# Two layer norms applied on POOL instead of VectorE in a fused transformer block

## What was changed

POOL gets `ln_apply`: x minus the mean as one instruction over 128x512, and the product with the reciprocal deviation as a second. In the paired iterations it stands where `rest_for_norm` stood for norm 0 and norm 2, and VectorE's `ln1_norm(a + 1)` and `ln_norm(2, s, x2, h3)` are gone. Norm 1, the norms of the filling iterations and the first norm 2 of iteration 3 stay as they were. `Since` is a semaphore counted from a later first batch.

```diff
+class Since:
+    def __init__(self, signal, first):
+        self.sem, self.of, self.first = signal.sem, signal, first
+
+    def at(self, batch, count=None):
+
+        return self.of.at(batch - self.first, count)
...
+        less_mean = [Since(sig("less_mean0"), 4), None, Since(sig("less_mean2"), 2)]
...
+            def ln_apply(n, j, src, dst, taken):
+
+                _, mom, _, rs = stats[n]
+                hold(pool, taken, j - 1)
+                pool.tensor_tensor(dst[:, :, :], src[:, :, :], mom[:, 0, :].unsqueeze(2).to_broadcast([P, NC, D]),
+                                   ALU.subtract).then_inc(less_mean[n].sem, 1)
+                hold(pool, rstd[n], j)
+                hold(pool, less_mean[n], j)
+                pool.tensor_tensor(dst[:, :, :], dst[:, :, :], rs[:, :].unsqueeze(2).to_broadcast([P, NC, D]),
+                                   ALU.mult).then_inc(ln[n].sem, NC)
...
                 if there(a + 1):
                     rsqrt_var(0, a + 1)
-                    rest_for_norm(0, a + 1)
+                    ln_apply(0, a + 1, xa, h1, h1_T)
                 if A:
                     q_hats(a, 0)
...
                     square(f2, e)
-                rest_for_norm(2, s)
+                ln_apply(2, s, x2, h3, h3_T)
                 if A:
                     q_hats(a, 3)
...
                     sums_of(a, 0)
-                if there(a + 1):
-                    ln1_norm(a + 1)
                 if E:
                     c_norm(s)
...
                     relu(f2, e, 7)
-                ln_norm(2, s, x2, h3)
                 if A:
                     sums_of(a, 3)
```

## What the kernel has to compute

```python
def _layernorm(x, axis=-1, eps=1e-05):
    m = jnp.mean(x, axis=axis, keepdims=True)
    v = jnp.var(x, axis=axis, keepdims=True)
    return (x - m) / jnp.sqrt(v + eps)

# attention A: 16 heads of 64; q = softmax(q * SCALE, -1), k = softmax(k, -2), out = (k^T v) applied to q, w_out, b_out
# ffn: token shift mix, sigmoid(r) * (relu(k)^2 @ W_v)
# attention B: 16 heads of 8 with rotary tables, softmax over 512 keys, W_O
x = x + _L0_attn_a_ref(_layernorm(x, axis=-1), L0_attn_a_w_qkv, L0_attn_a_w_out, L0_attn_a_b_out)
x = x + _L0_ffn_ref(_layernorm(x, axis=-1), L0_ffn_W_r, L0_ffn_W_k, L0_ffn_W_v, L0_ffn_mu_r, L0_ffn_mu_k)
x = x + _L0_attn_b_ref(_layernorm(x, axis=-1), L0_attn_b_W_Q, L0_attn_b_W_K, L0_attn_b_W_V, L0_attn_b_W_O)
x = x + _L0_ffn_ref(_layernorm(x, axis=-1), L0_ffn_W_r, L0_ffn_W_k, L0_ffn_W_v, L0_ffn_mu_r, L0_ffn_mu_k)
```

## The kernel as it stood

| what | value |
|---|---|
| time, median of 3 runs (lowest to highest) | 1005.83 us (1004.83 to 1007.34) |
| the profiled execution: its time, its span | 1004.03 us, 1002.2 us |
| PE busy | 915.6 us (91%) |
| PE weight loads busy | 532.2 us (53%) |
| DVE busy | 651.2 us (65%) |
| ACT busy | 674.6 us (67%) |
| POOL busy | 505.9 us (50%) |
| chain that ended last, by engine | PE 64%, DVE 14%, ACT 13%, issue 5% |
| DVE L926, h1 from xa, 128x128, mean of one | 328 ns |
| DVE L926, h3 from x2, 128x128, mean of one | 497 ns |
| DVE L1101, quotient cT, 13 times: shortest, median, longest | 691, 2836, 2858 ns |

### Its profile

The page is one execution under the profiler, slowest core; times in us unless marked ns, Lnnn a source line. Parts: engine busy times, 40 slices in busy tenths (PEclk is TensorE's granted clock), DMA queues, the critical chain, the costliest instruction groups (busy, mean ns, idle before and its releaser), DMA issues.

```text
span 1002.2 us, 24337 instructions
## 1 busy us (share of the span) xinstructions
PE 915.6 (91%) x9807; PEld 532.2 (53%) x9807; DVE 651.2 (65%) x1542; ACT 674.6 (67%) x671; POOL 505.9 (50%) x346
## 2 busy tenths in 40 slices
PE   4987989999999999999999999999999998797973
PEld 3775545555555555555555555555555555332322
DVE  4777656668586777668586777668586565635233
ACT  4465677777777777777777777777777777665860
POOL 3758284645566475545566475545566464405000
PEclk9999999999999999999999999999999999998995
DMA  5013243233241423233241423233232323123210
GB/s 165 23 33 103 60 126 90 90 98 115 62 132 52 137 66 98 94 98 115 61 130 54 137 66 101 91 96 116 61 118 57 127 67 121 50 72 99 71 31 16
DMA packets 68669, 87.64 MB, mean 87 GB/s; under 512 B 13633, under 2 KB 40130, under 8 KB 68546
## 3 DMA queue, kind: packets, MB, share of 16 engines
q1 hardware_dynamic: 68546, 85.96, 28.4%
HBM read 16.19 MB, written 20.97 MB: 37 GB/s over the span
## 4 chain that ended last, share of the span: by engine, by line
PE 64%; DVE 14%; ACT 13%; issue 5%; SPq 2%; POOL 1%; DMA 1%; ACTq 0%; DVEq 0%
PE PS L1607 17%; PE PS L1563 9%; PE PS L1407 8%; ACT work L704 6%; PE PS L1409 5%; PE PS L1408 5%; PE PS L1475 5%; PE PS L1521 4%; ACT work_b L704 3%; DVE cT L1099 3%; PE PS L1515 3%; DVE cT L1101 3%; PE PS L1402 2%; PE PS L1504 2%; PE PS L1580 1%
## 5 line engine op out<-in xcount | busy, mean ns | idle before, releaser
L704 ACT ACTIVATE work<-PS 128x2048 f32<-128x2048 f32 x150 | 281.6, 1877 | 53.7 <-PE PS L1563 53.7
L694 ACT ACTIVATE work<-PS 128x512 f32<-128x512 f32 x256 | 152.5, 599 | 175.3 <-PE PS L1409 173.5
L454 POOL TENSOR_TENSOR rs<-ve,half_neg 128x4 f32<-128x4 f32 x64 | 64.8, 1012 | 335.7 <-DVE ve L919 335.7
L1607 PE MATMUL PS<-work,v 128*32 128x512 f32 x1368 | 175.1, 604 | 0.5 <-ACT work L711 0.5
L467 POOL TENSOR_TENSOR work<-work,q_rcp 128x1024 f32<-128x1024 f32 x64 | 122.3, 1911 | 96.4 <-DVE q_rcp L971 59.0
L704 ACT ACTIVATE work_b<-PS 128x2048 f32<-128x2048 f32 x74 | 138.9, 1877 | 24.1 <-PE PS L1563 23.9
L1407 PE MATMUL PS<-wqk,h1h 128*128 128x512 f32 x256 | 124.9, 488 | 5.7 <-issue 2.6
L1563 PE MATMUL PS<-q_st,k_st 32*128 32x512 f32 x896 | 113.8, 496 | 17.6 <-ACT work L704 7.8
L1409 PE MATMUL PS<-wqk,h1l 128*128 128x512 f32 x256 | 101.5, 396 | 0.0
L1408 PE MATMUL PS<-wqk,h1h 128*128 128x512 f32 x256 | 101.2, 395 | 0.0
L1029 DVE SCALAR_TENSOR_TENSOR gated<-gate,PS 128x512 f32<-128x512 f32 x32 | 22.0, 688 | 110.5 <-PE PS L1528 110.5
(11 more groups left out here) (166 smaller groups left out, 1670.6 us busy)
## 6 DMA issues: line engine op xcount, KB each, us to landing
qkv_scratch<-qkv_sb SPq DMA_DIRECT2D x16, 768.0 KB, 4.6
rot<-qkv_sb SPq DMA_DIRECT2D x32, 256.0 KB, 2.4
k_st<-qk_hi SPq DMA_DIRECT2D x128, 64.0 KB, 2.1
q_st<-qk_hi SPq DMA_DIRECT2D x128, 64.0 KB, 2.1
k_st<-qk_lo SPq DMA_DIRECT2D x128, 64.0 KB, 2.1
q_st<-qk_lo SPq DMA_DIRECT2D x128, 64.0 KB, 2.1
parted<-U SPq DMA_DIRECT2D x52, 128.0 KB, 2.9
xa<-in_attn_a_x SPq DMA_DIRECT2D x16, 256.0 KB, 3.3
```

What stands on the lines that cost most here:

```text
L454: pool.tensor_tensor(rs[:, :], ve[:, :], half_neg[:, :], ALU.pow).then_inc(rstd[n].sem, 1)
L694: act.activation((EQ, EK)[r // 2][c % 2][:, (r % 2) * 512:(r % 2) * 512 + 512], PS[:, bank, :], ACT.Exp)\
L704: act.activation(probs_of(z, b, n), PS[:, 0:4, :], ACT.Exp).then_inc(z["s_exp"].sem, 1)
L1607: mm = pe.matmul(PS[32 * h:32 * h + 32, 6, :], v_flat[p][:, kc, at:at + 32], probs_of(z, b, n)[:, h, :], start=(n % 8 == 0), stop=(n % 8 = ...
```

## Forecast, written ahead of the run

The prediction took TensorE as the bound, its matmul chunks alternating with ScalarE's exponentials, 56.4 us per paired iteration. Saving 0.32 us in 11 iterations, 3.5 us, with nothing from VectorE's relief or the second norm, gave 1002.3 us, range 999.5 to 1008.5.

## Measured

Run time stayed within half a per cent, down by 0.44%.

| | before | after |
|---|---|---|
| time, median (lowest to highest) | 1004.97 us (1004.33 to 1007.34) | 1001.20 us (999.88 to 1002.70) |
| ratio, 95% interval | | 0.9956, 0.9942 to 0.9970 |
| the profiled execution: time, span | 1004.03, 1002.2 us | 1002.70, 1000.9 us |

The changed kernel is faster by 3.8 us by the medians. In a second measurement it stood at 0.9975 of the kernel before, interval 0.9953 to 0.9998: a smaller gain, just outside the first interval, though the two intervals overlap. The profiled execution of the changed kernel is the slowest of those behind its median, so the spans differ by only 1.3 us.

What follows compares the result with a forecast made beforehand.

Steps and rivals of the forecast that it cites:

- Taking the eight instructions off VectorE gives nothing by itself: VectorE's normalising instructions, about 1.1 us and 1.75 us an iteration: VectorE is idle before most of what TensorE waits for.
- h1 and h3 come later and have time to spare: Norm results from POOL: h1 about 0.9 us later, read some 16 us later; h3 about 1.4 us later, 3 us spare.
- The quotient asks first and gets its turn before the rope sum: POOL's rope work starts 0.8 us later; VectorE's quotient waits only for POOL's product, ending near 568.9 instead of 570.5.
- The rival that rested on that: POOL keeps its turn between product and sum; quotient and M_sb 0.8 us later, 11 times: 1014.6 us; slower overall 0.18.
- What TensorE gets back passes on to the end: ScalarE has idle time there, so TensorE's 0.32 us in each of 11 iterations shortens the whole kernel by 3.5 us.
- 0.32 us in 11 iterations: TensorE, M's matmuls to the scores behind attn_out: 3.46 us instead of 3.78 us where both norms are, 3.5 us altogether.

## Review

### Why the prediction was right: a turn on VectorE, not less work

The prediction was 1002.3 us, range 999.5 to 1008.5, with faster the likeliest; measured were 1001.2 us and, again, 1002.0 us.

**The main cause.** POOL begins its rope instructions 0.8 us later, because two instructions of 1.04 us stand where it had rested 1.4 us. VectorE's quotient cT, over two SBUF tiles (0.69 us when alone), used to start 0.1 us behind a POOL instruction of 2.38 us and ended 0.55 us behind that one's end, 2.84 us in all. Now it waits only for the rest of an earlier one and lasts 1.18 us. The copy of M_sb, a small matrix that TensorE multiplies with next, stands three instructions behind the quotient and is no longer late: TensorE's weight loads waited for it ten times, 4.9 us in all, in ten iterations of the kernel before, and never in the changed one. An iteration takes 56.09 us instead of 56.39 us, in ten iterations. One spare POOL instruction of 0.56 us in the otherwise unchanged kernel gave the same 0.3 us an iteration (ratio 0.9982, 0.9964 to 1.0000). Copying M_sb two instructions earlier, with the quotient as long as ever, gave it as well (0.9975, 0.9955 to 0.9995). With both norms on POOL and POOL delayed by 1.5 us more, the quotient took 2.7 us, the ten waits for M_sb were back (3.5 us), and the kernel was back at 1.0000 (0.9978 to 1.0021) of the time before.

**"Taking the eight instructions off VectorE gives nothing by itself": held.** With the norm ahead of attention B's projections alone on POOL, 1.75 us an iteration off VectorE, the kernel was not faster (ratio 1.0029, 1.0010 to 1.0048), and eight of ten iterations kept their long quotient. With the other norm, the one ahead of attention A, alone on POOL, 1.06 us off VectorE, nine iterations took as little time as with both (504.51 and 504.61 to 504.78 us, against 507.47 us before).

**"h1 and h3 come later and have time to spare": held.** These are the results of the two norms, ahead of attention A and of attention B. In the trace after, h1 is done at 560.94 us and h3 at 602.13 us; TensorE begins to transpose them at 576.57 and 605.57 us, 15.6 and 3.4 us later. No wait of TensorE for either norm appears.

**"The quotient asks first and gets its turn before the rope sum": held.** The rope sum is the last of POOL's three rope instructions. Forecast was an end of the quotient 1.6 us earlier; against the start of TensorE's matmuls that make M_sb it ends 1.65 us earlier. POOL kept no turn across the gap of about 0.08 us between the end of its product (567.48 us) and its sum (567.56 us). The rival that rested on that, in which the quotient ends 0.8 us later and the kernel takes 1014.6 us, is refuted for this gap. By the Trainium skill's page "SBUF — State Buffer", section "SBUF: two separate sides", a VectorE instruction with two SBUF inputs and a GpSimd instruction that reads SBUF share an exclusive lock, which the one that starts first holds for its whole instruction while the other is blocked. The trace agrees: the quotient takes 0.69 us alone and up to 2.86 us when second, POOL's sum 2.38 us alone and up to 2.89 us when second.

**"What TensorE gets back passes on to the end": held.** It gets back 0.31 us between the start of the matmuls that make M_sb and the next scores (3.47 us instead of 3.78 us), and the whole iteration is 0.30 us shorter.

**The size: 0.32 us in 11 iterations was the forecast, 0.30 us in ten is what the traces show.** That the time measured came so near the 1002.3 us forecast is in part luck. Two of the thirteen quotients had been short before, in iteration 4 (0.77 us) and in iteration 15 (0.69 us); only the second had been taken into account. That it could become long was not. Iteration 15 is a toss-up. There POOL's product of the sine starts when a DMA has landed, and the quotient and the rope sum ask within 0.1 us of each other. In one execution of the changed kernel POOL was first, here POOL and then VectorE,

```profile
791.17 2.38 POOL L501 TENSOR_TENSOR mask_cos<-mask_cos,rot 128x1024 f32<-128x1024 f32 x1
...
791.28 2.82 DVE L1124 TENSOR_TENSOR cT<-parted,cT 128x512 f32<-128x512 f32 x1
```

and in another, of the same kernel, VectorE was:

```profile
791.16 2.87 POOL L501 TENSOR_TENSOR mask_cos<-mask_cos,rot 128x1024 f32<-128x1024 f32 x1
...
791.11 0.69 DVE L1124 TENSOR_TENSOR cT<-parted,cT 128x512 f32<-128x512 f32 x1
```

That iteration took 56.56 us with the long quotient and 56.15 us with the short one. From M_sb's copy in iteration 3 to that in iteration 16 the kernel before took 731.05 us and the two executions of the changed one 728.38 and 727.81 us. So the traces account for 2.7 to 3.2 us. The first measurement, 3.8 us by the medians, has an interval of 3.0 to 5.8 us; the second, 3.1 us by the medians, has one of 0.2 to 4.7 us. Nothing beside the turn is needed for the second, and what is above 3.2 us in the first is not attributed.

**What stays open.** That the norm ahead of attention B's projections, alone on POOL, made the kernel slower (ratio 1.0029, 1.9 us by the medians) is explained only as to its place. Its nine common iterations are 0.7 us shorter than before, and 1.3 of the 1.9 us lie outside the span of the engines' work: there that kernel has 2.1 to 3.4 us, and every execution of the others 1.7 to 1.9 us. The cause is not shown.

### What to carry to other kernels

When a short VectorE instruction with two SBUF inputs shows a duration several times that of its fastest instance, look for a POOL instruction that always ends just before it (by 0.55 us here), and for what is queued behind it on VectorE. Moving one of the two in time can be all that a change of the load brings: here 0.56 us of spare work on POOL shortened the iterations as much as the whole change, which took 49 us of work off VectorE. Such a gain hangs on a margin: check how far the two requests are apart (0.7 us here in the common iterations, 0.1 us in iteration 15), and prefer a cure that doesn't hang on it, such as issuing the copy that TensorE waits for ahead of work that nobody waits for, which here took nine iterations to 504.57 us with one line moved.

### What the runs showed of the hardware that was not expected

**The run-to-run spread of this kernel, some microseconds, is as large as the effect, and much of it arises outside the steady iterations.** In the first paired iteration TensorE waits 4.3 to 5.2 us for the stacks of q (eight traces). After it the granted clock is for a while at 0.5, the lower level of 1.2 GHz, and comes back at differing moments. Windows of the kernel before (stretch, length, busy time of PE, its weight loads, DVE, ACT, POOL, granted clock, DMA share, GB/s):

```profile
95.00:100.00 5.00, 0.83 (x8) 0.63 (x6) 3.53 (x7) 0.60 (x1) 4.92 (x4) 1.00 0.43 117
100.00:105.00 5.00, 4.33 (x75) 2.86 (x75) 3.73 (x15) 2.12 (x2) 3.05 (x4) 0.66 0.46 127
105.00:110.00 5.00, 4.08 (x31) 1.78 (x31) 4.79 (x15) 4.49 (x4) 1.81 (x2) 1.00 0.05 13
```

and of the kernel with only norm 0 on POOL:

```profile
95.00:100.00 5.00, 1.09 (x10) 0.90 (x9) 3.27 (x7) 0.60 (x1) 4.92 (x4) 1.00 0.41 108
100.00:105.00 5.00, 4.46 (x75) 3.14 (x75) 3.73 (x13) 1.88 (x1) 3.06 (x4) 0.53 0.41 118
105.00:110.00 5.00, 4.25 (x17) 2.20 (x19) 4.25 (x15) 3.32 (x4) 4.04 (x4) 0.50 0.16 39
```

M_sb's copy in iteration 5 then stands at 233.29 us in one and at 235.09 us in the other, although the second kernel is the faster one. Over the eight traces the copy in iteration 3 already stands between 120.15 and 123.61 us. The end varies as well: from M_sb's copy in iteration 16 to the end of the span one execution of the changed kernel took 151.4 us (849.49 to 1000.9) and another 147.9 us (848.97 to 996.9). For effects of 0.3%, distances inside the steady iterations (504.5 to 504.8 us in five traces with M_sb in time, 507.5 us before) decide what whole times alone do not.

**The exclusion cuts both ways.** When the quotient took its turn first, the POOL instruction that asked for its own during it grew: the rope sum took 2.70 us instead of 2.38 us when it asked during a quotient that had itself waited, and 2.87 us in iteration 15, where the quotient began 0.05 us ahead of it.
